# Row sums of a banded attention by padded matrix products, a new order of its steps, and changes at the end of the first layer

## The edit

In the banded attention, the exponentials no longer sum rows. The row sums are 32 more products a block, of the whole transposed probabilities with a block of padded ones, into columns 128 to 255 of bank 7; VectorE takes the reciprocal of those 128 columns and multiplies. The spreading, transposing and copying of the reciprocals are gone. All copies out of bank 6 are ScalarE's. The order of TensorE is new: scores run further ahead, and the products of the block before are cut in three parts, each put behind one transpose of a unit. The extra work of the linear attention in bank 6 comes one block earlier, and the first products of the linear attention and of the hidden layer are issued in the last block.

At the first layer's end, half of the evictions of the normalized hidden layer and both of the normalized MLP input go from ScalarE to VectorE; three tiny activations load the Silu, Gelu and Exp tables ahead of their use; of the 18 steps for the FP4 weights, 4 and not 7 stand before the last statistics; the second FP4 part's input is taken later in pair 1; and TensorE makes 6 products that nobody reads, between the MLP and the last transposes.

```diff
-FP4_BEFORE = 7
+FP4_BEFORE = 4
...
-                        ins = act.activation(pr[u % 3][:, j, :], S[:, j, P:2 * P], ACT.Exp,
-                                             bias=nmx[:, u % 4, j:j + 1], accum_out=den[:, u // 4 % 2, h:h + 1])
+                        ins = act.activation(pr[u % 3][:, j, :], S[:, j, P:2 * P], ACT.Exp, bias=nmx[:, u % 4, j:j + 1])
...
+                win_exps(0)
+                win_exps(1)
+                for n in range(T):
+                    for k in range(4):
+                        win_whole(4 * n + k)
+                        if 4 * n + 2 + k < 4 * T:
+                            win_exps(4 * n + 2 + k)
...
                 def win_norm(n):
                     dve.wait_ge(*win_pv(b, n + 1))
-                    dve.wait_ge(*win_rdT(b, n + 1))
-                    dve.tensor_tensor(winT[:, n * P:(n + 1) * P], bank(7)[:, 0:P], rdT_w[:, :], ALU.mult)\
+                    link(dve.reciprocal(rden_w[:, :], bank(7)[:, P:2 * P]))
+                    dve.tensor_tensor(winT[:, n * P:(n + 1) * P], bank(7)[:, 0:P], rden_w[:, :], ALU.mult)\
                        .then_inc(win_out.sem, 1)
...
+                def win_weights(n):
+                    win_sum(n, P, lambda h: ones_pad[:, 24 - 8 * (h % GH):56 - 8 * (h % GH)], whole, n == 0, False)\
+                        .then_inc(win_whole_used.sem, 1)
...
+                win_qk(0)
+                win_qk(1)
+                for n in range(T + 1):
+                    if n < T:
+                        win_qk(4 * n + 2)
+                        win_qk(4 * n + 3)
+                        win_transpose(4 * n)
+                    if n:
+                        win_before(n - 1)
+                    if n < T:
+                        win_transpose(4 * n + 1)
+                    if n + 1 < T:
+                        win_qk(4 * n + 4)
+                    if n:
+                        win_weights(n - 1)
+                    if n < T:
+                        win_transpose(4 * n + 2)
+                    if n + 1 < T:
+                        win_qk(4 * n + 5)
+                    if n:
+                        win_own_values(n - 1)
+                    if n < T:
+                        win_transpose(4 * n + 3)
+                    if n in (1, 2, 3, 4, 5, 7):
+                        key_products(n)
+                    if n == T - 1:
+                        hidden(0)
+                        hidden(1)
+                        lin_products(0)
+                key_products(T)
...
                 drain_sumT(1)
-                ln_squares(0, s0)
-                for f in range(FB):
-                    drain_fT(f, 0)
-                ln_squares(1, s0)
-                for f in range(FB):
-                    drain_fT(f, 1)
+                for a in range(2):
+                    ln_squares(a, s0)
+                    drain_fT(0, a)
+                    drain_fT(1, a)
...
+                load_table(0, ACT.Silu)
...
+                load_table(1, ACT.Gelu)
...
+                load_table(2, ACT.Exp)
...
-                    if i == 1:
-                        fp4_parts(1)
...
                         if m % 2 == 0:
                             v_part(m)
+                    if i == 1:
+                        fp4_parts(1)
...
                 mixed_part(1)
+                feature_part(2, 0)
                 ln_var_part(0, 0)
+                feature_part(3, 0)
+                ln_norm_part(0, xa, s0, 0)
+                feature_part(2, 1)
                 ln_var_part(1, 1)
-                ln_norm_part(0, xa, s0, 0)
+                feature_part(3, 1)
+                normed_part(0)
                 ln_norm_part(1, xa, s0, 1)
+                normed_part(1)
...
                 hidden_out(0)
+                transpose_half("hT", 0, xa, 3)
                 hidden_out(1)
-                transpose_half("hT", 0, xa, 3)
                 transpose_half("hT", 1, xa, 4)
...
+                def keep_clock():
+
+                    for _ in range(3):
+                        mm(bank(4)[:, 0:2 * P], ident, cst[:, 0:2 * P])
+
+                keep_clock()
+                pe.wait_ge(*ln_mean(b, 4))
+                keep_clock()
```

More of the change, by code:

```diff
@@ L71 @@
      ("sumT0", "a", "b4"), ("mixed0", "v", "b0"), ("sumT1", "a", "b5")]
[1 row of a table removed]
-    + [(f"fT_{f}1", "a", ("b1", "b2", "b6", "b7")[f]) for f in range(FB)]
-    + [("ffn0", "a", "b4"), ("ffn1", "a", "b5"), ("hT0", "a", "b0"), ("hT1", "a", "b3")]
[1 row of a table added]
+    + [(f"fT_{f}1", "aavv"[f], ("b1", "b2", "b6", "b7")[f]) for f in range(FB)]
+    + [("ffn0", "a", "b4"), ("hT0", "v", "b0"), ("ffn1", "a", "b5"), ("hT1", "v", "b3")]
     + [(f"w1_{f}0", "a", ("b1", "b2", "b6", "b7")[f]) for f in range(FB)]
@@ L198, in program @@
         ones = sb("ones", [P, P])
+        table = sb("table", [P, 3])
         rsum = sb("rsum", [P, 2])
@@ L236, in program @@
         nmx = sb("nmx", [P, 4, GH])
[L237 to L240, removed]
+        rden_w = sb("rden_w", [P, P])
+        ones_pad = sb("ones_pad", [P, 56])
         with ExitStack() as selectors:
@@ L622, in lin_mask @@
                         .then_inc(lin_own.sem, 1)
[L624 to L636, removed]
+                pad_values(0)
+                for n in range(T):
+                    for u in range(4 * n, 4 * n + 3):
+                        win_mask(u)
+                    if n + 1 < T:
+                        pad_values(n + 1)
+                    win_mask(4 * n + 3)
+                    if n == 4:
                         pool.wait_ge(*scan_out(b, 1))
                         pool.tensor_tensor(z2[:, :], z0[:, :], qf[:, :], ALU.mult).then_inc(den_in.sem, 1)
+                    elif n == 6:
+                        pool.wait_ge(*den_rec(b, 1))
+                        pool.tensor_copy(lin_rd, z1[:, P:2 * P].rearrange("p (t h) -> p t h", h=H0).unsqueeze(3)
+                                         .broadcast_to([P, T, H0, E0])).then_inc(den_wide.sem, 1)
+                    if n in (1, 2, 3, 5, 6, 7):
+                        mask_queries(n - 1 - (n > 4))
                 for n in range(5):
@@ L779, in win_whole @@
                     if u >= 6:
-                        act.wait_ge(*win_pv(b, (u - 6) // 4 + 1))
-                    act.activation(whole[u % 6].rearrange("p j r -> p (j r)"), bank(6), ACT.Copy).then_inc(win_w_a.sem, 1)
+                        act.wait_ge(*win_whole_used(b, (u - 6) // 4 + 1))
+                        act.wait_ge(*win_own(b, u - 5))
+                    act.activation(whole[u % 6].rearrange("p j r -> p (j r)"), bank(6), ACT.Copy).then_inc(win_w.sem, 1)
                 def win_exps(u):
@@ L816, in _, with lin_rden @@
+                win_exps(1)
+                for n in range(T):
+                    for k in range(4):
+                        win_whole(4 * n + k)
+                        if 4 * n + 2 + k < 4 * T:
+                            win_exps(4 * n + 2 + k)
+                    if n in (1, 2):
+                        act.wait_ge(*ktok_full(b, n))
+                        act.activation(ktok[:, 4 * (n - 1):4 * n, :], bank(6).rearrange("p (t c) -> p t c", t=4), ACT.Copy)\
                            .then_inc(ktok_out.sem, 1)
[L817 to L820, removed]
+                def lin_rden(k):
+                    act.wait_ge(*rdl_full(b, k + 1))
+                    act.activation(rdenT[:, k * 512:(k + 1) * 512], bank(6), ACT.Copy).then_inc(rdl_out.sem, 1)
@@ L821, in lin_copy @@
+                lin_rden(0)
                 def lin_copy(n):
@@ L843, in drain_sumT, with hidden_gelu @@
                        .then_inc(by_a.sem, 1)
+                def hidden_gelu(t):
+                    act.wait_ge(*fc_full(b, t + 1))
+                    act.activation(hid[:, t, :], bank(4 + t % 2), ACT.Gelu, accum_out=hst[:, 0, t:t + 1])\
+                       .then_inc(fc_gelu.sem, 1)
+                hidden_gelu(0)
+                hidden_gelu(1)
                 for n in range(T):
                     lin_copy(n)
[L847 to L850, removed]
+                    if n == 0:
+                        lin_rden(1)
+                    if 1 <= n < 4:
+                        hidden_gelu(2 * n)
+                        hidden_gelu(2 * n + 1)
                     if 1 <= n < 5:
@@ L874, in ln_squares, with load_table @@
                     ins.then_inc(ln_sq.sem, 1)
+                def load_table(k, func):
+                    act.activation(table[:, k:k + 1], ones[:, 0:1], func)
                 drain_sumT(1)
-                ln_squares(0, s0)
-                for f in range(FB):
-                    drain_fT(f, 0)
-                ln_squares(1, s0)
-                for f in range(FB):
-                    drain_fT(f, 1)
+                for a in range(2):
+                    ln_squares(a, s0)
+                    drain_fT(0, a)
+                    drain_fT(1, a)
                 act.wait_ge(wstage_in, 16 * 6)
@@ L1209, in kv_evac, with win_rows @@
```

(105 more changed lines are left out.)

80 lines of the change are left out of this document (23 added, 57 removed), and 2 rows, old and new, of the table JOBS.

## The computation

```python
# layer 0, on x of (4, 1024, 128); 16 heads of 8 features in both attentions
xn = layernorm(x)
a  = ln(xn, g1, b1)
attn_out = banded(a)       # softmax over the last 128 keys of each query: band = (s >= r+1) & (s <= r+128)
ssm_out  = linattn(a)      # causal linear attention with elu(q)+1.0001, elu(k)+1.0001, divided by its sums
x1 = xn + (attn_out + ssm_out) @ Wo + bo
s  = x1 + gelu(ln(x1, gm, bm) @ W1 + b1m) @ W2 + b2m
g  = silu(ln(gelu(xn @ tern(W_fc).T), ln_w, ln_b) @ tern(W_proj).T)
x  = x + s * g
# layer 1: causal softmax attention, 16 heads of 64, gated by silu of an FFN
# whose weights and inputs go through a blockwise FP4 quantization (18 GpSimd steps a part)
xn = layernorm(x)
x  = x + attention(xn) * silu(fp4_ffn(xn))
```

## The kernel as it stood

| what | us |
|---|---|
| median of 3 runs (435.93 to 457.09) | 436.85 |
| the profiled execution, its own time | 436.07 |
| its span, slowest core | 434.2 |
| first row maximum of the banded attention begins | 49.05 |
| the chain's last stretch of TensorE out of the banded attention begins (after the last copy of a transposed unit) | 154.46 |
| first layer norm squares behind the linear attention begin | 190.85 |
| last row statistics of the first layer begin (power on GpSimd) | 227.31 |
| busy over the span: TensorE 359.0, its weight loads 246.1, VectorE 260.2, ScalarE 235.5, GpSimd 242.0 | |

### Its profile

One profiled execution on the slowest core, in us unless ns is written; L12 is line 12 of the kernel. 1 busy time (PEld: TensorE's weight loads), 2 busy tenths in 40 slices (PEclk: granted clock), 3 DMA queues, 4 the chain that ended last, 5 costly groups with the idle time before them and its releaser, 6 DMA issues.

```text
span 434.2 us, 7184 instructions; the slowest of 8 cores (430.5 to 434.2 us)
## 1 busy us (share of the span) xinstructions
PE 359.0 (83%) x2687; PEld 246.1 (57%) x2687; DVE 260.2 (60%) x406; ACT 235.5 (54%) x660; POOL 242.0 (56%) x183
## 2 busy tenths in 40 slices
PE   0189697777887889999948785999998999998995
PEld 0146565556666645568735454666564666665673
DVE  1625967657548547765763486556668755676333
ACT  1338376654536556579543645565667654756530
POOL 4390064665465473625958999990005994699200
PEclk9999756886567699999988996999999999999999
DMA  7500400000000000000000000000000000000000
GB/s 193 177 0 0 149 1 2 0 3 2 2 0 2 0 2 2 2 2 2 2 0 0 0 2 0 2 1 2 0 2 1 2 2 0 3 2 0 2 2 24
DMA packets 3826, 6.33 MB, mean 15 GB/s; under 512 B 528, under 2 KB 2896, under 8 KB 3536
## 3 DMA queue, kind: packets, MB, share of 16 engines
q1 hardware_dynamic: 3216, 4.67, 3.9%
q10 hardware_dynamic: 576, 1.20, 0.9%
HBM read 5.61 MB, written 0.26 MB: 14 GB/s over the span
## 4 chain that ended last, share of the span: by engine, by line
PE 66%; DVE 16%; ACT 11%; issue 3%; DMA 2%; POOL 1%; DVEq 0%; ACTq 0%; POOLq 0%
PE pair L1467 51%; PE pair L1820 7%; PE pair L1565 4%; DVE probs L1192 2%; DMA xs<-x 2%; DVE pair L1178 2%; ACT probs L933 2%; ACT tmp L872 1%; ACT big L865 1%; DVE nm L1359 1%; DVE nmx L1185 1%; DVE qsc L1089 1%; DVE qsc L1091 1%; POOL st L542 1%; DVE x L1317 1%
## 5 line engine op out<-in xcount | busy, mean ns | idle before, releaser
L1359 DVE TENSOR_REDUCE nm<-pair 128x1 f32<-128x1024 f32 (+3 forms) x64 | 49.7, 817 | 25.8 <-PE pair L1467 25.8
L790 ACT ACTIVATE probs<-pair,nmx 128x128 f32<-128x128 f32 x128 | 45.2, 383 | 17.5 <-DVE nmx L1185 17.5
L700 POOL TENSOR_SCALAR fp_w<-fp_a 128x704 f32<-128x704 f32 (+2 forms) x20 | 42.3, 2116 | 1.8
L597 POOL TENSOR_TENSOR probs<-probs,cst 128x512 f32<-128x512 f32 x17 | 21.6, 1269 | 29.4 <-ACT probs L781 24.7
L684 POOL TENSOR_TENSOR fp_a<-fp_a,qsc 128x704 f32<-128x704 f32 (+2 forms) x4 | 5.9, 1484 | 49.3 <-DVE qsc L1091 36.2
L1565 PE MATMUL pair<-cst,probs 128*128 128x128 f32 x128 | 27.5, 353 | 6.4 <-DVE probs L1192 4.3
L933 ACT ACTIVATE pb<-pair,nm 128x1024 f32<-128x1024 f32 (+3 forms) x32 | 25.1, 793 | 14.1 <-DVE nm L1359 14.1
L933 ACT ACTIVATE probs<-pair,nm 128x1024 f32<-128x1024 f32 (+3 forms) x32 | 25.1, 791 | 11.1 <-DVE nm L1359 11.0
L1467 PE MATMUL pair<-kT_hi,qT_hi 64*128 64x512 f32 (+1 forms) x96 | 21.0, 432 | 12.2 <-ACT pb L933 7.8
L790 ACT ACTIVATION_READ_ACCUMULATOR probs<-pair,nmx 128x1 f32 x128 | 28.6, 223 | 0.0
L1467 PE MATMUL pair<-KT,QT 32*128 32x256 f32 (+1 forms) x128 | 23.3, 359 | 2.9 <-ACT probs L790 2.2
(11 more groups left out here) (295 smaller groups left out, 1015.4 us busy)
## 6 DMA issues: line engine op xcount, KB each, us to landing
wts<-wtab SPq DMA_DIRECT2D x1, 1216.0 KB, 13.2
hw<-head_w SPq DMA_DIRECT2D x1, 1024.0 KB, 6.4
cst<-ctab ACTq DMA_DIRECT2D x1, 523.0 KB, 13.4
xs<-x SPq DMA_DIRECT2D x1, 512.0 KB, 8.2
wv<-wv_t SPq DMA_DIRECT2D x1, 512.0 KB, 4.6
wo<-wo_t SPq DMA_DIRECT2D x2, 256.0 KB, 5.4
wts<-wtab ACTq DMA_DIRECT2D x1, 384.0 KB, 13.5
row<-rtab ACTq DMA_DIRECT2D x1, 256.0 KB, 13.7
```

What stands on the lines that cost most here:

```text
L597: pool.tensor_tensor(own_p[u % 6], whole[u % 6], cst[:, C_KLE:C_KLE + P].unsqueeze(1).broadcast_to([P, GH, P]), ALU.mult)\
L700: flink(pool.tensor_scalar((fz0 if n == 3 else fz1)[:, 0:size], fa_, op, None, ALU.is_gt))
L790: ins = act.activation(pr[u % 3][:, j, :], S[:, j, P:2 * P], ACT.Exp, bias=nmx[:, u % 4, j:j + 1], accum_out=den[:, u // 4 % 2, h:h + 1])
L1359: dve.tensor_reduce(nm1[:, i % 2, h, j:j + 1], scores_of(j, h), X, ALU.max, negate=True).then_inc(s_max, 1)
```

## Forecast, written ahead of the run

The prediction took the banded attention, with no engine full, to be bound by handing to and fro through bank 6 and VectorE's copies. Sum: 436.85 - 26 (banded attention) - 4 (layer's end) + 3 (second layer) = 410 us, range 396 to 426.

## Timing with the edit

The kernel now needs 3.8% less time.

The changed kernel takes 423.7 us in the median of four runs (418.5 to 428.27), the kernel before 436.39. The runs of 418.5 and 420.12 us stand to those of before as 0.9615 (95% interval 0.9558 to 0.9672): 3.9% faster, about 17 us. The forecast was 410 us, minus 27.

The account below looks back on a forecast made before the run.

Parts of the forecast that it names:

- Minus 26 us in the banded attention: Banded attention: removing the hop through bank 6 and filling TensorE saves 3.3 us a block, times 8, some 26 us.
- a block of 9.7 us: Banded attention: a block takes 9.7 us, not one engine's 7.5, since four engines in a ring do not fit perfectly.
- its clock should stay high: Banded attention: with TensorE filled, its clock stays high, as in the linear attention, busy all of 16 us at 1.00.
- Nothing for the linear attention: Linear attention: the forecast sum has no term for this stage.
- Minus 4 us at the end of the first layer: Layer's end: four evictions of about 0.67 us and a 1.28 us table load leave ScalarE's chain; VectorE gets slack.
- VectorE gets slack from fewer GpSimd steps: First layer's end: fewer GpSimd steps there give VectorE slack, part of the minus 4 us.
- Plus 3 us in the second layer: Second layer: three GpSimd steps of about 3 us move in, second FP4 part starts later, pair 2's query transposes may wait.
- minus 1: Layer's end and second layer together: minus 4 us and plus 3 us.
- The other side: Banded attention: clock near 0.6, block about 12.5 us, nothing won, total 437 us; chance within 2% 0.12, slower 0.04.

## Review

### Why the prediction was right in direction and too large

**The main cause.** The banded attention became faster, by 19.2 us on the median core (107.5 to 88.3 us), because the new order of TensorE, with every copy of a transposed unit on ScalarE, fills its waits, and its clock then stays at full for most of the stage: a block takes 9.05 us at full clock, where it took 12.8 to 15.8 at a mean clock of 0.60 to 0.75 before. That is not the padded row sums: with these alone in the old order the kernel took 433.07 us, a ratio of 0.990, and the stage 105.4 us, 2.1 less.

How much of the other 17.1 us is the shorter ring of waits and how much the clock, no run was made to separate. Two comparisons in the traces say that both count. With the padded sums in the old order the mean clock of the stage was 0.74 to 0.76; the slowest core of the changed kernel had 0.75 as well and took 96.0 us against 105.4. That makes some 9 us for the order at a like clock and the rest for the higher clock of the other cores (0.83 to 0.84), an estimate. And at full clock in both, the fourth block (from its first row maximum to the next block's) took 9.7 us in the old order (on the one core that had full clock there) and 9.05 in the new, the fifth 12.6 and 10.9; the linear attention's extra work lies one block apart in the two orders, so this is rough. On the core that fell back, a block mostly at half clock took 15.5 us in the new order, no less than most blocks of before. So much of what the order wins, it wins where the clock is up.

**Minus 26 us in the banded attention: mechanism right, size too large.** The forecast was a block of 9.7 us against "13 us", the stage's 105 us divided by 8. Most of the miss lies in the 13. The 105 us hold the tail behind the last row maximum, which the change doesn't shorten: from the first row maximum to the last, 31 units take 95.8 us before and 77.1 after (one core, 49.0 to 144.9 and 48.7 to 125.8), which is 12.4 and 9.95 us a block. The saving is 2.4 us a block and not 3.3. The 9.7 came close to the 9.95 in part by luck, as two errors cancel. A plain block at full clock took less, 9.05 us. But "its clock should stay high" holds for the later blocks alone, and the block that holds VectorE's scan of 2.45 us (work of the linear attention) took 10.9 us even at full clock. At the start TensorE waits for the first maxima and exponentials, falls to 0.50 and keeps it from 50 to 77 us. With unread products in those waits the clock held through the first block and the stage took 85.2 us in the median, and 82.6 on the one core whose clock stayed highest (0.94 over the stage): 24.9 us less than before, close to the forecast.

**The slowest core.** The forecast treated all cores as one. In a wait of 1.62 us behind VectorE's scan, one core of eight fell to half clock for about 20 us and later for 10 more. The other seven had the same wait and kept the clock, so what else it takes is not known. Its stage took 96.0 us, 8 more than the others, and it sets the time: 16.0 us won there where the median core won 20.9.

**Nothing for the linear attention.** It gained 3.5 us (30.8 to 27.3), unforeseen. It does so too where only the banded part is changed; the first products of this stage are issued in the last banded block. That this is the reason was not tested.

**Minus 4 us at the end of the first layer: it came out at plus 0.5 on the median core.** The step that failed is "VectorE gets slack from fewer GpSimd steps". ScalarE's chain did get shorter, by 2.6 us to the first gate. But it so handed GpSimd its FP4 input earlier, while VectorE still normalized; four instructions of 1.11 us took 6.02, TensorE waited 3.36 us for them, and the MLP began later. On six of eight cores the clock then was at half for 7 us behind this wait. The two cores that kept it took 43.8 us, a gain of 2.2 in the place of the forecast 4. With GpSimd held back until VectorE was done no core fell, and the end of the layer took 41.0 us on all: 2.8 us less than on those two, 5.5 less than on the six. This is an engine off the path that, made free earlier, runs into one on the path.

**Plus 3 us in the second layer: right in size, plus 2.8.** The reason given named both items, the three FP4 steps moved behind the statistics and the later input of the second FP4 part, as if each had its price. It is not so. With seven steps put back alone the layer took 203.2 us, not less; with the later place put back too, 195.9. And in the changed kernel GpSimd had no gap before the second part, so the earlier place alone could not have helped either. GpSimd came free at 256.2 us and its input was there at 256.1: each item by itself delays the second part at least as far as both (for the four steps this is read from the timeline, not run), and together they cost 4.5 us against the kernel with both put back. TensorE waits 2.69 us for GpSimd's result. That the sum of the two last stages came out 3.3 us above that of before, where the forecast had minus 1, is the miss of the layer's end.

**The other side.** That the clock stays near 0.6 did not come to pass, except on single cores in parts of the stage. At 0.75, the mean clock of the slowest core, the stage still gained 11.5 us.

### What to carry to other kernels

Read the gain of a tighter order at the clock that it will have, block by block, and keep filling and tail out of the block's price. A wait of TensorE can be paid twice, once itself and once by the half clock behind it (at the layer's end here, 2.8 and 2.7 us), and the slowest of eight cores sets the time; look at every core. Before work is taken off one engine, list what its earlier end will start, and beside which instructions that will run. Where one item put back gains nothing, see whether a second one sets the same time before calling the first free.

### What the runs showed that was not expected

In the changed kernel TensorE stayed at 0.50 from 50 to 77 us on core 5, busy 8.2 of 9 us, and from 47 to 64 us on core 3. Cores with the same instructions followed one of a few patterns: the intervals between normalizations were 11.6, 9.1, 10.9, 9.1, 11.5 us on most cores and 9.0, 9.0, 15.5, 12.8, 14.5 us on core 3, and they came again within 0.2 us in different kernels. Coming to full clock about 10 us earlier, as core 3 did, mostly did not help. Besides the kernel with unread products at the start, five kernels with the new order have eleven such cores: nine fell for 20 us at the scan and took 95.0 to 96.1 us for the stage; two fell for 3.4 us only and took 86.0. The usual pattern takes 87.4 to 88.5.

A GpSimd copy of 128x128 elements took 0.29 us by itself and 2.29 beside VectorE's scan of 2.45 us.
